# A vision tower with attention and routed experts: value matmuls of two steps issued together, per-head bookkeeping done for two heads at a time

## The chip, the cores and the metric

The program runs on one core of a Trainium2 chip. The metric is the device time of one execution in microseconds, the median of three runs. Its engines are TensorE (PE in the rows; PEld is its weight load), VectorE (DVE), ScalarE (ACT), GpSimd (POOL) and SyncE (SP, which here only issues transfers).

## The reference

Eight images of 1024 tokens with 29 features are embedded to 128 channels, a class token is put in front (1025 tokens), and two attention layers follow, each with 8 heads of 16 channels. The second one is followed by a mixture of 64 experts, two per token, with a capacity.

```
x1 = layernorm(x)
q, k, v = x1 @ wq, x1 @ wk, x1 @ wv                       # 8 heads of 16 channels
p = softmax(einsum('bqhd,bkhd->bhqk', q, k) * dh ** -0.5)
x = x + einsum('bhqk,bkhd->bqhd', p, v).reshape(B, S, H) @ wo
x2 = layernorm(x)
probs = softmax(x2 @ wr);  gate_v, gate_i = top_k(probs, 2)
# tokens go to their experts' slots, gelu(buf @ w1 + b1) @ w2 + b2, and back
```

All arithmetic is in float32.

## The kernel before, in words

There are 16 attentions (8 images, 2 layers), and the kernel gives each a *slot*. A slot goes over 8 heads and, in a head, over 8 chunks `c` of 128 tokens: 64 *steps* `t`. In a step TensorE runs four matmuls of 512 columns and one block of value matmuls:

- two *maximum* matmuls (L455) of the head three ahead, scores with the query on the partitions; VectorE reduces each to its row maximum (L890). They use three PSUM banks in turn, so the matmul of number `u` waits until the reduction of number `u - 3` is done (`bank_free`).
- two *score* matmuls (L472) of the head itself, with the key on the partitions; ScalarE takes the exponential of each (L818) into one of four buffers `pr[t % 4]`. They too use three banks in turn.
- the *values* (L482) of the step before: four matmuls of 256 columns side by side in four column strips of the array, added up over the 8 chunks in one bank, `psV`. In the trace each is two instructions.

A maximum matmul and a score matmul use different halves of the array's rows and run beside each other.

Per head there is bookkeeping. `row_maxima` (L894) joins the maxima of the chunks, `class_key` (L899) and `class_exp` (L711) treat the class token's key, `turn_maxima` (TensorE L461, "tm") transposes the maxima so that SyncE can put them as a row into the stacked queries; with that row the score matmul itself subtracts the maximum. At a head's end ScalarE copies the value sums (`take_values`, L727), `turn_values` (TensorE L489 and L490, "tv") transposes them back, and VectorE splits off the denominators (L907, L909), takes reciprocals (L914) and divides (L919). GpSimd adds the class token's part (`class_share`, L1302).

Beside that, each slot does *chores* for its neighbours: it finishes the attention before (ct0, ct1: transposes of the context, L565; oc, o0, o1: output projection, L571) and prepares the next one (e0, e1: embedding, L502; norm0, norm1: normalisation on ScalarE, L715; stat0, stat1: statistics on VectorE, L927; nt0, nt1: transposes, L508; q0, q1, k0, k1: projections, L516, whose high half ScalarE and whose low half VectorE takes, L763 and L980; ntc, qc, ck, cc, cq0, cq1, cexp, pt, co, cf: the class token; v0, v1, vc: values). Two slots of four carry embedding and routing as well.

The order is written out by hand in a table, `STEP`: at which of the 64 steps a chore is issued. On TensorE a chore comes after the score and value matmuls of its step, on VectorE one step later, between the two reductions of that step. All chores and transposes share one PSUM bank, `psX`, in the order that `turns` makes of the table; each waits until the one before it has been copied out (`xfree`). Engines work through their own lists in order and wait on semaphores.

Of the kernel before, what the change touches and what calls it, by code (L numbers as in the profile page):

```python
# [16 lines left out]
P = 128  # L17
D = 128
H = 8
C = D // H  # L20
B = 8
# [15 lines left out]
def later(n):  # L37
# [16 lines left out]

# [3 lines left out]

# [1 line left out]

    "xa": 40, "xb": 42, "xc": 44, "lga": 45, "lgb": 46, "rmaxa": 46, "rmaxb": 47, "rexp": 50, "ridxa": 48,
    "ridxb": 49, "roha": 50, "rohb": 51, "posa": 55, "posb": 56, "rred": 58, "routa": 59, "routb": 60, "routc": 61,
}
FINISH = ("tv7", "ct0", "ct1", "oc", "o0", "o1")
# [6 lines left out]
def turns(k, prev, nxt):  # L71
# [7 lines left out]
    order += [(NC * h + 1, 0, "tm%d" % (h + 2)) for h in range(H) if nxt or h + 2 < H]  # L79
    order += [(NC * h + 3, 0, "tv%d" % (h - 1)) for h in range(1, H)]  # L80

# [5 lines left out]
PROLOGUE = list(EMBED + PREPARE) + ["tm0", "tm1"]  # L87
# [35 lines left out]
def build(nc, x, cls_tok, pe, tokW, wq1, wk1, wv1, bq1, bk1, bv1, wo1, bo1,  # L123
# [3 lines left out]
    with ctx:  # L127
# [67 lines left out]
        mT = sb("mT", [NC, 2, P], F32R)  # L195
# [5 lines left out]
        den = sb("den", [P, 2, NC, H])  # L201
# [51 lines left out]
        xm = psX[0:NC, 0:P]  # L253
        xav = psX[:, 0:2 * P]
# [47 lines left out]
        def _(sp):  # L302
# [15 lines left out]
            for h in range(H):  # L318

                p0 = HALF * (h % 2) + GRP  # L320
                sp.dma_start(kst[p0:p0 + 1, h // 2, :].bitcast(F32), mT[:, 0, :].bitcast(F32)).then_inc(s["minus"], 16)
# [19 lines left out]
            def maxima_rows(h):  # L341

                for i in range(2):
                    p0 = HALF * i + GRP
                    sp.dma_start(qst[p0:p0 + 1, h // 2, :].bitcast(F32),
                                 mT[:, i, :].bitcast(F32)).then_inc(s["mrow%d" % i], 16)

            def sp_slot(z):
# [5 lines left out]
                sp.wait_ge(s["xfree"], z.turn("tm3") + 1)  # L354
                maxima_rows(2)
# [5 lines left out]
                sp.wait_ge(s["xfree"], z.turn("tm5") + 1)  # L361
                maxima_rows(4)
# [4 lines left out]
                sp.wait_ge(s["xfree"], z.turn("tm7") + 1)  # L367
                maxima_rows(6)
                if z.nxt:
# [3 lines left out]
                    sp.wait_ge(s["xfree"], z.turn("tm9") + 1)  # L373
# [13 lines left out]
            sp.wait_ge(s["xfree"], z.turn("tm1") + 1)  # L387
# [49 lines left out]
        def _(pe_):  # L437
# [20 lines left out]
            def turn_maxima(z, n, h, name):  # L458
                turn(z, name)
                pe_.wait_ge(s["mr"], n * H + h + 1)  # L460
                pe_.transpose(xm, mr[:, h, :].bitcast(F32), ident[:, :]).then_inc(s["xfull"], 1)  # L461
# [95 lines left out]
            def finish(z, name):  # L557

                a, w = (z.k - 1) % 4 // 2, (z.k - 1) % 2
                turn(z, name)  # L560
                if name in ("ct0", "ct1"):
                    i = int(name[2])
                    pe_.wait_ge(s["ctx"], H * z.n)
# [76 lines left out]
            for h in range(3):  # L640
# [3 lines left out]
                if h < 2:  # L644
                    turn_maxima(z, 0, h, "tm%d" % h)
# [816 lines left out]
```

## Time and profile before

| | |
|---|---|
| three runs | 2866.26, 2855.58, 2850.81 us; median 2855.58 |
| profiled execution | 2853.66 us, its span 2851.9 us |
| TensorE busy | 2325.0 us, 82% of the span |
| VectorE busy | 1900.2 us, 67% |
| ScalarE busy | 1614.0 us, 57% |
| GpSimd busy | 729.8 us, 26% |
| mean granted TensorE clock | 0.917 of full speed |

Busy time counts an instruction from start to end, so two that overlap on one engine count once, and a matmul's end is modelled: a busy TensorE is not one at its peak. The numbers in a row after `|` are busy time, the mean length of one, and the idle time of the engine just before such instructions with what ended it.

### The profile page before, as it was taken

How to read it: one execution, taken by the hardware profiler on the slowest of the kernel's cores; microseconds unless marked ns; L12 is line 12 of the kernel's file. 1: busy time of each engine (PE TensorE's matmuls, PEld its weight loads, DVE VectorE, ACT ScalarE, POOL GpSimd, SP SyncE). 2: the span in 40 equal slices, each digit the busy share in tenths (PEclk: the TensorE clock that was granted, in tenths of full speed). 3: DMA queues.
4: the chain of work that ended last, by engine and by line, in shares of the span. 5: the costliest groups of instructions: out<-in, count | busy, mean ns of one | idle time of the engine just before them, and what ended most of it. 6: DMA issues, size and time to landing. Idle time of an engine off the chain costs nothing.

```text
span 2851.9 us, 59587 instructions
## 1 busy us (share of the span) xinstructions
PE 2325.0 (82%) x17992; PEld 1259.4 (44%) x17992; DVE 1900.2 (67%) x4529; ACT 1614.0 (57%) x3289; POOL 729.8 (26%) x1090
## 2 busy tenths in 40 slices
PE   3878999999899999989999998999944999999000
PEld 2323334344333434433343443333423999999000
DVE  2867888887888888787888878788732444444122
ACT  1357777667677766667776666777721444444000
POOL 1152010342401034240103334010243111111766
PEclk9999999999999999999999999999966999999555
DMA  1363202121120212112021211202002555554442
GB/s 36 66 168 86 36 13 49 32 42 37 31 36 13 49 27 40 32 33 35 14 48 25 40 32 30 35 13 43 14 14 75 156 156 156 157 157 141 100 99 66
DMA packets 142013, 173.47 MB, mean 61 GB/s; under 512 B 27831, under 2 KB 101058, under 8 KB 141744
## 3 DMA queue, kind: packets, MB, share of 16 engines
q1 hardware_dynamic: 122288, 122.76, 19.5%
q0 software_dynamic: 19456, 47.37, 6.2%
q8 instruction: 138, 2.26, 0.3%
q14 instruction: 131, 1.07, 0.1%
HBM read 71.26 MB, written 51.91 MB: 43 GB/s over the span
## 4 chain that ended last, share of the span: by engine, by line
PE 42%; issue 30%; POOL 11%; DVE 11%; ACT 3%; SPq 2%; DMA 1%; DVEq 0%; POOLq 0%; ACTq 0%
PE ps L455 10%; PE ps L684 8%; PE psV L482 7%; DVE mxu L890 4%; POOL slots_in L1330 3%; PE ps L674 3%; PE ps L675 2%; PE ps L676 2%; PE psX L516 2%; POOL G L1397 1%; SPq L338 1%; POOL N L1397 1%; POOL sm L1264 1%; PE psX L666 1%; ACT pr L818 1%
## 5 line engine op out<-in xcount | busy, mean ns | idle before, releaser
L890 DVE TENSOR_REDUCE mxu<-ps 128x1 f32<-128x512 f32 x2048 | 1335.3, 683 | 346.1 <-PE ps L455 334.2
L818 ACT ACTIVATE pr<-ps 128x512 f32<-128x512 f32 x2048 | 1114.7, 594 | 396.1 <-PE ps L472 374.6
L455 PE MATMUL ps<-kst,qst 64*128 64x512 f32 x2048 | 821.4, 477 | 30.8 <-DVE mxu L890 10.2
L472 PE MATMUL ps<-qst,kst 64*128 64x512 f32 x2048 | 823.7, 471 | 25.3 <-ACT pr L818 14.8
L482 PE MATMUL psV<-pr,vt 128*32 128x256 f32 x8192 | 682.5, 406 | 7.2 <-ACT avs L727 4.1
L455 PEld LDWEIGHTS ps<-kst,qst 64*128 64x128 f32 x2048 | 336.7, 194 | 378.4 <-DVE mxu L890 276.0
L472 PEld LDWEIGHTS ps<-qst,kst 64*128 64x128 f32 x2048 | 335.4, 191 | 46.5 <-ACT pr L818 34.0
L482 PEld LDWEIGHTS psV<-pr,vt 128*32 128x32 f32 x8192 | 165.7, 110 | 371.4 <-issue 249.3
L1302 POOL TENSOR_TENSOR Ut<-vcb,pck 128x128 f32<-128x128 f32 x128 | 51.3, 410 | 853.6 <-ACT pck L711 837.5
L684 PE MATMUL ps<-ctxT,pr 128*128 128x128 f32 x2048 | 238.9, 275 | 0.0
L684 PEld LDWEIGHTS ps<-ctxT,pr 128*128 128x128 f32 x2048 | 236.1, 192 | 1.4
L1191 DVE TENSOR_TENSOR hb<-ps,x 128x512 f32<-128x512 f32 x64 | 44.3, 692 | 260.7 <-PE ps L684 260.7
L862 ACT ACT_TABLE_LOAD x32 | 41.1, 1283 | 291.2 <-PE ps L676 291.2
L1381 POOL DMA_DIRECT2D slots_out<-hb x64 | 48.2, 753 | 417.1 <-DVE hb L1191 398.5
L862 ACT ACTIVATE pr<-ps,b1t 128x512 f32<-128x512 f32 x256 | 153.2, 697 | 0.4
L1330 POOL DMA_INDIRECT slots_in<-x,sidx x144 | 140.8, 978 | 46.1 <-issue 46.1
L674 PE MATMUL ps<-kh,qh 128*128 128x512 f32 x256 | 116.1, 454 | 1.4
L675 PE MATMUL ps<-kh,ql 128*128 128x512 f32 x256 | 102.4, 400 | 0.0
L676 PE MATMUL ps<-kl,qh 128*128 128x512 f32 x256 | 102.0, 399 | 0.0
L1251 POOL TENSOR_TENSOR sm<-st 128x9 f32<-128x9 f32 x32 | 6.8, 212 | 322.9 <-DVE st L927 321.6
L674 PEld LDWEIGHTS ps<-kh,qh 128*128 128x128 f32 x256 | 79.7, 311 | 11.4 <-ACT pr L862 10.9
L675 PEld LDWEIGHTS ps<-kh,ql 128*128 128x128 f32 x256 | 81.0, 316 | 0.1
(222 smaller groups left out, 2592.1 us busy)
## 6 DMA issues: line engine op xcount, KB each, us to landing
qst<-qh SPq DMA_DIRECT2D x256, 64.0 KB
kst<-kh SPq DMA_DIRECT2D x256, 64.0 KB
slots_in<-G POOLq DMA_DIRECT2D x64, 256.0 KB, 5.0
N<-slots_in SPq DMA_DIRECT2D x64, 256.0 KB, 4.3
nT<-in_w SPq DMA_DIRECT2D x64, 256.0 KB, 4.4
ctxT<-in_w SPq DMA_DIRECT2D x64, 256.0 KB, 2.7
slots_out<-hb POOLq DMA_DIRECT2D x64, 256.0 KB, 3.8
qst<-ql SPq DMA_DIRECT2D x128, 64.0 KB
```

What stands on the lines that cost most here:

```text
L455: pe_.matmul(ps[:, 3 + u % 3, :], qst[half, h // 2, c * P:(c + 1) * P], kst[half, h // 2, 512 * i:512 * i + 512], start=True, stop=True).t ...
L472: pe_.matmul(ps[:, u % 3, :], kst[half, h // 2, c * P:(c + 1) * P], qst[half, h // 2, 512 * i:512 * i + 512], start=True, stop=True).then_ ...
L482: mm = pe_.matmul(psV[32 * j:32 * j + 32, 0:256], vt[:, w, c, h, :], pr[:, t % 4, 256 * j:256 * j + 256], start=(c == 0), stop=(c == NC - 1))
L516: mm = pe_.matmul(psX[:, :], (wq if name[0] == "q" else wk)[:, a, :], nT[:, 1 + 4 * i:5 + 4 * i, :].rearrange("p c s -> p (c s)"), start=T ...
L674: pe_.matmul(ps[:, f, :], w1h[i][:, f:F:FC], xh[i], start=True, stop=False)
L675: pe_.matmul(ps[:, f, :], w1l[i][:, f:F:FC], xh[i], start=False, stop=False)
L676: pe_.matmul(ps[:, f, :], w1h[i][:, f:F:FC], xl[i], start=False, stop=True).then_inc(s["hp"], 1)
L684: mm = pe_.matmul(ps[:, 4 + i, c * P:(c + 1) * P], hid[i][:, f, c * P:(c + 1) * P], w2t[i][:, f, :], start=(f == 0), stop=(f == FC - 1))
L818: act.activation(pr[:, t % 4, 512 * i:512 * i + 512], ps[:, (2 * t + i) % 3, :], ACT.Exp, scale=SCALE).then_inc(s["exp"], 1)
L862: act.activation(hid[i][:, f, :], ps[:, f, :], ACT.Gelu_apprx_tanh, bias=b1t[:, f, bass.ds(e, 1)]).then_inc(s["gl"], 1)
L890: dve.tensor_reduce(mxu[:, w, h, c, i:i + 1], ps[:, 3 + u % 3, :], AX_X, ALU.max).then_inc(s["p1u"], 1)
L1330: pool.indirect_dma_start(out=slots_in, out_offset=bass.IndirectOffsetOnAxis(ap=sidx[:, c, k:k + 1], axis=0), in_=x2[:, c, :], in_offset=N ...
```

## The change

In an odd step no value matmuls are issued; after the scores of an even step come those of the two steps before it. The bookkeeping is done once for two heads: one reduction, subtraction, exponential, transpose and copy of maxima for a pair, one group of four value transposes, one reciprocal and one division. The split of value sums and the class share stay one instruction per head but are done in one place. The denominators are stored head by head. The tails and waits are counted in pairs (`HP` = 4), "tm" and "tv" are numbered by pair, and the table `STEP` is new: a line or two of it stand in the diff.

```diff
-    "tv7": 2, "ct0": 3, "ct1": 4, "oc": 5, "o0": 6, "o1": 7,
+    "oc": 1, "tv3": 2, "ct0": 5, "ct1": 6, "o0": 7, "o1": 8,
...
-    "nt0": 24, "nt1": 26, "q0": 28, "q1": 29, "k0": 31, "k1": 32, "ntc": 34, "qc": 36, "ck": 38,
+    "nt0": 26, "nt1": 28, "q0": 30, "q1": 31, "k0": 33, "k1": 34, "ntc": 36, "qc": 37, "ck": 39,
...
-            def turn_values(z, n, h, name):
+            def turn_values(z, n, p, name):
                 turn(z, name)
-                pe_.wait_ge(s["avs"], n * H + h + 1)
-                pe_.transpose(xav[:, 0:P], avs[:, h % 2, 0:P], ident[:, :])
-                pe_.transpose(xav[:, P:2 * P], avs[:, h % 2, P:2 * P], ident[:, :]).then_inc(s["xfull"], 1)
+                pe_.wait_ge(s["avs"], n * H + 2 * p + 2)
+                for j in range(4):
+                    mm = pe_.transpose(psX[:, j * P:(j + 1) * P], avs[:, j // 2, (j % 2) * P:(j % 2 + 1) * P],
+                                       ident[:, :])
+                mm.then_inc(s["xfull"], 1)
...
-                        if c >= 1:
-                            values(n, w, h, c - 1)
-                        elif h >= 1:
-                            values(n, w, h - 1, NC - 1)
-                        elif z.prev:
-                            values(z.n - 1, 1 - w, H - 1, NC - 1)
-                        if c == 1 and h + 2 < H:
-                            turn_maxima(z, n, h + 2, "tm%d" % (h + 2))
...
-                        if c == 3 and h >= 1:
-                            turn_values(z, n, h - 1, "tv%d" % (h - 1))
...
+                        for back in (2, 1) if c % 2 == 0 else ():
+                            if c >= 2:
+                                values(n, w, h, c - back)
+                            elif h >= 1:
+                                values(n, w, h - 1, NC - back)
+                            elif z.prev:
+                                values(z.n - 1, 1 - w, H - 1, NC - back)
+                        p = h // 2
+                        if c == 1 and h % 2 == 1 and p + 1 < HP:
+                            turn_maxima(z, n, p + 1, "tm%d" % (p + 1))
...
+                        if c == 3 and h % 2 == 0 and p >= 1:
+                            turn_values(z, n, p - 1, "tv%d" % (p - 1))
...
-            def row_maxima(n, w, h):
-                dve.wait_ge(s["p1u"], UNITS * n + (TAKEN_0 + U_HEAD * (h + 1)))
-                dve.tensor_reduce(mr[:, h, :], mxu[:, w, h, :, :], AX_X, ALU.max).then_inc(s["mr"], 1)
+            def row_maxima(n, w, p):
+                dve.wait_ge(s["p1u"], UNITS * n + (TAKEN_0 + U_HEAD * (2 * p + 2)))
+                dve.tensor_reduce(mr[:, 2 * p:2 * p + 2, :], mxu[:, w, 2 * p:2 * p + 2, :, :], AX_X,
+                                  ALU.max).then_inc(s["mr"], 1)
...
-            def weigh(z, w, h, name):
+            def weigh(z, w, p, name):
                 dve.wait_ge(s["xfree"], z.turn(name) + 1)
-                dve.reciprocal(den[:, w, :, h], den[:, w, :, h]).then_inc(s["rden"], 1)
+                dve.reciprocal(den[:, w, 2 * p:2 * p + 2, :], den[:, w, 2 * p:2 * p + 2, :]).then_inc(s["rden"], 1)
```

On TensorE, in the first slot, three steps with a maxima transpose before (L455 maximum, L472 score, L482 value matmuls, L461 the transpose):

```order
L482 MATMUL psV<-pr,vt 32x256 x4
L455 MATMUL ps<-kst,qst 128x512
L472 MATMUL ps<-qst,kst 128x512
L455 MATMUL ps<-kst,qst 128x512
L472 MATMUL ps<-qst,kst 128x512
L482 MATMUL psV<-pr,vt 32x256 x4
L461 MATMUL psX<-ident,mr 8x128
```

and the same place now (L456, L474, L484, L462 are the same four):

```order
L484 MATMUL psV<-pr,vt 32x256 x8
L456 MATMUL ps<-kst,qst 128x512
L474 MATMUL ps<-qst,kst 128x512
L456 MATMUL ps<-kst,qst 128x512
L474 MATMUL ps<-qst,kst 128x512
L462 MATMUL psX<-ident,mr 16x128
L456 MATMUL ps<-kst,qst 128x512
L474 MATMUL ps<-qst,kst 128x512
L456 MATMUL ps<-kst,qst 128x512
L474 MATMUL ps<-qst,kst 128x512
L484 MATMUL psV<-pr,vt 32x256 x8
```

The values of a step no longer stand between its scores and the next ones: four maximum matmuls follow each other, with the transpose between the second and the third.

On TensorE, between the two query projections q0 and q1 (L516) before:

```order
L516 MATMUL psX<-nT,wq 128x512
L455 MATMUL ps<-kst,qst 128x512
L472 MATMUL ps<-qst,kst 128x512
L455 MATMUL ps<-kst,qst 128x512
L472 MATMUL ps<-qst,kst 128x512
L482 MATMUL psV<-pr,vt 32x256 x4
L516 MATMUL psX<-nT,wq 128x512
```

and now (L520 is the projection):

```order
L520 MATMUL psX<-nT,wq 128x512
L456 MATMUL ps<-kst,qst 128x512
L474 MATMUL ps<-qst,kst 128x512
L456 MATMUL ps<-kst,qst 128x512
L474 MATMUL ps<-qst,kst 128x512
L520 MATMUL psX<-nT,wq 128x512
```

q1 follows q0 with one step's scores between and no values; for the key projections, whose second one now stands in an even step, both value blocks lie between.

## Rows read from the trace of the kernel before

**Rows 1.** The page: busy us (share of the span) xinstructions; the chain that ended last.

```profile
PE 2325.0 (82%) x17992; PEld 1259.4 (44%) x17992; DVE 1900.2 (67%) x4529; ACT 1614.0 (57%) x3289; POOL 729.8 (26%) x1090
...
PE 42%; issue 30%; POOL 11%; DVE 11%; ACT 3%; SPq 2%; DMA 1%; DVEq 0%; POOLq 0%; ACTq 0%
```

**Rows 2.** Score matmuls (L472): duration ns min/median/max, first and last start us.

```profile
L472 PE MATMUL ps<-qst,kst x2048: 383/493/793, 113.0 to 2088.1; 64*128 64x512 f32 x187
```

**Rows 3.** Two slots: us, busy us (count) per engine, granted clock, DMA share, GB/s.

```profile
365.21:484.40 119.19, 109.78 (x903) 46.81 (x903) 97.47 (x224) 88.98 (x188) 10.97 (x32) 0.97 0.17 30
484.40:613.85 129.45, 117.47 (x965) 51.90 (x965) 109.60 (x281) 88.00 (x187) 35.75 (x53) 0.95 0.17 32
```

**Rows 4.** Groups by line, whole execution: busy us, mean ns | idle before, releaser.

```profile
L890 DVE TENSOR_REDUCE mxu<-ps 128x1 f32<-128x512 f32 x2048 | 1335.3, 683 | 346.1 <-PE ps L455 334.2 <-issue 1.2
L818 ACT ACTIVATE pr<-ps 128x512 f32<-128x512 f32 x2048 | 1114.7, 594 | 396.1 <-PE ps L472 374.6 <-PE psV L482 2.5 <-issue 0.5
...
L482 PE MATMUL psV<-pr,vt 128*32 128x256 f32 x8192 | 682.5, 406 | 7.2 <-ACT avs L727 4.1 <-ACT pr L818 0.4
L455 PEld LDWEIGHTS ps<-kst,qst 64*128 64x128 f32 x2048 | 336.7, 194 | 378.4 <-DVE mxu L890 276.0 <-issue 57.9 <-DMA kst<-kl 7.6
...
L508 PE MATMUL psX<-ident,N 128*128 128x128 f32 x128 | 22.3, 300 | 26.1 <-ACT N L715 25.2 <-ACT nT L752 0.7
...
L894 DVE TENSOR_REDUCE mr<-mxu 128x8 fp32r<-128x24 f32 x128 | 21.5, 168 | 0.1
...
L565 PE MATMUL psX<-ident,U 128*128 128x128 f32 x128 | 20.5, 283 | 15.3 <-DVE U L919 14.6 <-ACT ctxT L787 0.7
```

**Rows 5.** Timeline of a step without chores: start us, length us, engine, line.

```profile
1009.41 0.50 PE L455 MATMUL ps<-kst,qst 64*128 64x512 f32 x1
...
1009.75 0.39 PE L455 MATMUL ps<-kst,qst 64*128 64x512 f32 x1
...
1010.08 0.64 PE L482 MATMUL psV<-pr,vt 128*32 128x256 f32 x8
...
1010.65 0.50 PE L455 MATMUL ps<-kst,qst 64*128 64x512 f32 x1
```

**Rows 6.** Timeline around a waiting reduction and a waiting matmul.

```profile
1000.98 0.50 PE L455 MATMUL ps<-kst,qst 64*128 64x512 f32 x1
...
1001.51 0.69 DVE L890 TENSOR_REDUCE mxu<-ps 128x1 f32<-128x512 f32 x1 [1.08 <-PE ps L455]
...
1003.39 1.27 DVE L890 TENSOR_REDUCE mxu<-ps 128x1 f32<-128x512 f32 x2
...
1003.70 0.27 PE L461 MATMUL psX<-ident,mr 128*8 128x128 f32 x1
...
1004.12 0.49 PE L472 MATMUL ps<-qst,kst 64*128 64x512 f32 x1
...
1004.72 0.50 PE L455 MATMUL ps<-kst,qst 64*128 64x512 f32 x1
1004.76 0.60 ACT L818 ACTIVATE pr<-ps 128x512 f32<-128x512 f32 x1 [0.48 <-PE ps L472]
...
1004.80 0.49 PE L472 MATMUL ps<-qst,kst 64*128 64x512 f32 x1
1005.22 0.16 PEld L482 LDWEIGHTS psV<-pr,vt 128*32 128x32 f32 x8 [0.24 <-issue]
```

**Rows 7.** Timeline of the two embedding chores e0 and e1.

```profile
1012.07 0.96 PEld L502 LDWEIGHTS psX<-tokw,xT 29*128 29x128 f32 x8 [0.41 <-issue]
...
1015.36 0.37 PE L502 MATMUL psX<-tokw,xT 29*128 29x128 f32 x1 [0.90 <-DVE hb L962]
```

**Rows 8.** Timeline of the chore ct1 and the step behind it.

```profile
492.93 0.42 PEld L565 LDWEIGHTS psX<-ident,U 128*128 128x128 f32 x4 [0.41 <-issue]
...
493.52 0.49 PE L455 MATMUL ps<-kst,qst 64*128 64x512 f32 x1
```

**Rows 9.** One step, from values to values, just after rows 7 (columns as rows 3).

```profile
1018.18:1020.34 2.16, 2.16 (x15) 0.70 (x13) 1.97 (x5) 1.47 (x4) 0.00 (x0) 0.50 0.00 0
```

More of the change, by code:

```diff
@@ L78, in turns @@
     order = [(STEP[n], 1, n) for n in names]
-    order += [(NC * h + 1, 0, "tm%d" % (h + 2)) for h in range(H) if nxt or h + 2 < H]
-    order += [(NC * h + 3, 0, "tv%d" % (h - 1)) for h in range(1, H)]
+    order += [(2 * NC * p + NC + 1, 0, "tm%d" % (p + 1)) for p in range(HP) if nxt or p + 1 < HP]
+    order += [(2 * NC * p + 3, 0, "tv%d" % (p - 1)) for p in range(1, HP)]
     rank = {n: i for i, n in enumerate(FINISH + EMBED + PREPARE + ROUTE)}
@@ L559, in finish @@
                 a, w = (z.k - 1) % 4 // 2, (z.k - 1) % 2
+                if name == "tv3":
+                    turn_values(z, z.n - 1, HP - 1, name)
+                    return
                 turn(z, name)
@@ L643, in _ @@
                         maxima(0, h, c, i)
-                if h < 2:
-                    turn_maxima(z, 0, h, "tm%d" % h)
+                if h == 1:
+                    turn_maxima(z, 0, 0, "tm0")
             slots(pe_, pe_slot)
             z = Outside(2 * B)
-            values(z.n - 1, 1, H - 1, NC - 1)
-            turn_values(z, z.n - 1, H - 1, "tv7")
-            for name in FINISH[1:]:
+            for back in (2, 1):
+                values(z.n - 1, 1, H - 1, NC - back)
+            for name in FINISH:
                 finish(z, name)
@@ L717, in normalise, with turn_maxima @@
                 return ins
-            def turn_maxima(z, n, h, name):
+            def turn_maxima(z, n, p, name):
                 act.wait_ge(s["xfull"], z.turn(name) + 1)
-                if h >= 2 or later(n):
-                    act.wait_ge(s["mrow%d" % (h % 2)], 16 * (n * (H // 2) + h // 2))
-                act.activation(mT[:, h % 2, :], xm, ACT.Copy).then_inc(s["xfree"], 1)
+                if p >= 1 or later(n):
+                    for r in range(2):
+                        act.wait_ge(s["mrow%d" % r], 16 * (n * HP + p))
+                act.activation(mT[:, :], xm, ACT.Copy).then_inc(s["xfree"], 1)
             def take_values(n, h):
@@ L844, in _ @@
                 prepare(z, name)
-            for h in range(2):
-                turn_maxima(z, 0, h, "tm%d" % h)
-                class_exp(0, h)
+            turn_maxima(z, 0, 0, "tm0")
+            class_exp(0, 0)
             slots(act, act_slot)
@@ new lines, in class_key, with split_values @@
+            def class_key(n, w, p):
+                dve.wait_ge(s["mr"], n * HP + p + 1)
+                dve.tensor_tensor(pck[:, 2 * p:2 * p + 2, :], mxu[:, w, 2 * p:2 * p + 2, :, 2],
+                                  mr[:, 2 * p:2 * p + 2, :].bitcast(F32), ALU.subtract).then_inc(s["pd"], 1)
+            def split_values(z, n, w, p, name):
+                dve.wait_ge(s["xfull"], z.turn(name) + 1)
+                dve.wait_ge(s["ut"], n * HP + p + 1)
+                for i in range(2):
+                    h = 2 * p + i
+                    dve.tensor_tensor(U[:, w, :, h, :].rearrange("p (j i) e -> p j i e", i=2),
+                                      xav[:, i, :, :, 0:C],
+                                      Ut[:, :, h, :].rearrange("p (j i) e -> p j i e", i=2), ALU.add)
+                    ins = dve.tensor_tensor(den[:, w, h, :].rearrange("p (j i) -> p j i", i=2), xav[:, i, :, :, C],
+                                            pck[:, h, :].rearrange("p (j i) -> p j i", i=2), ALU.add)
+                ins.then_inc(s["xfree"], 1)
@@ L1143, in _ @@
                         maxima(0, 0, h, c, i)
-                if h < 2:
-                    row_maxima(0, 0, h)
-                    class_key(0, 0, h)
+                if h == 1:
+                    row_maxima(0, 0, 0)
+                    class_key(0, 0, 0)
             slots(dve, dve_slot)
             z = Outside(2 * B)
-            split_values(z, z.n - 1, 1, H - 1, "tv7")
-            weigh(z, 1, H - 1, "tv7")
-            divide(z.n - 1, 1, H - 1)
-            for name in ("oc", "o0", "o1", "stat0a", "stat0b", "stat0c"):
+            finish(z, "oc")
+            split_values(z, z.n - 1, 1, HP - 1, "tv3")
+            weigh(z, 1, HP - 1, "tv3")
+            divide(z.n - 1, 1, HP - 1)
+            for name in ("o0", "o1", "stat0a", "stat0b", "stat0c"):
                 finish(z, name)
@@ L1367, in _ @@
             norm_next(Outside(-1))
-            for h in range(2):
-                class_share(0, 0, h)
+            class_share(0, 0, 0)
             slots(pool, pool_slot)
```

158 lines of the change are left out of this document (77 added, 81 removed), and 8 rows, old and new, of the table STEP.

## The prediction

> **What bounds the kernel now.** I read the page first: TensorE is busy 82% of the span, VectorE 67%, ScalarE 57%, GpSimd 26%, and the chain that ended last is 42% TensorE and 30% issue time [rows 1]. The edit touches the attention stretch, from the first score matmul at 113 us to the last at 2088 [rows 2]: 16 slots of 64 steps. So I then cut that into slots: one without routing takes 119.19 us with TensorE busy 109.78, VectorE 97.47, ScalarE 88.98; one with embedding and routing takes 129.45 with 117.47, 109.60 and 88.00 [rows 3]. TensorE is nearly full; VectorE stands some 10 us behind it per slot. The grouped rows say how the two meet: 2048 row-maximum reductions on VectorE, 683 ns each, and 2048 exponentials on ScalarE, 594 ns each, both idle before them mostly until TensorE had a result [rows 4]. Both read PSUM through three banks apiece, so TensorE can be at most three matmuls ahead of either.
>
> The timeline then gives the unit. A step with no chore is two maximum matmuls beside two score matmuls, then one block of value matmuls: it starts at 1009.41, its values at 1010.08, the next step at 1010.65 [rows 5]. That is 0.67 us for the score phase, 0.57 for the value block, 1.24 for the step, 2.48 for two, and TensorE does not pause in it. What a slot takes above 64 x 1.24 = 79 us is chores and waits.
>
> **Part 1: value matmuls of two steps together.** 512 blocks lose an entry and an exit of their own. TensorE's own need for a pair of steps: the second pair of matmuls in a phase ends 0.23 after the first (1009.91, 1010.14 [rows 5]), so four pairs take 0.67 + 2 x 0.23 = 1.13. Two value blocks in a row are not in the trace. Their bounds: 0.57 for the second, as when it stands alone, and 0.41, the mean of a single one of its matmuls [rows 4]. The nearest row is eight 128-column halves in a row, whose loads take 0.96 [rows 7], 0.11 from one to the next once the last load's 0.18 is taken off; a value block streams four such lengths, so I take 0.45. The pair then needs 1.13 + 0.57 + 0.45 = 2.15 against 2.48: 0.33 less.
>
> But four maximum matmuls now come without a value block between them, and there are three banks. The fourth waits until VectorE has reduced the first. From the trace [rows 6]: matmul start to reduction start 0.53 (1000.98, 1001.51); the reduction 0.68 [rows 4]; its end at 1004.66 to the released matmul at 1004.72, 0.05. So the fourth starts 1.26 after the first. Its score matmul follows 0.08 later (1004.72, 1004.80), the values 0.42 after that (1005.22), and they take 0.57 + 0.45. Sum: 0.53 + 0.68 + 0.05 + 0.08 + 0.42 + 1.02 = 2.78 from pair to pair. ScalarE's path through its three banks is no longer: 0.64 to the exponential (1004.12, 1004.76 [rows 6]), then 0.59. So a pair without chores becomes 0.30 longer, not 0.33 shorter. Over 512 pairs: **+154 us**; with the bounds of the second block +133 to +215.
>
> **Part 2: chores in the gap.** In that pair TensorE stands still for 2.78 - 2.15 = 0.63. A chore after an odd step's scores lies in this gap: with a chore of length c the values start at 0.67 + c + 0.67, blocked they start at 1.26 + 0.08 + 0.42 = 1.76, so c up to 0.42 is free. After an even step it follows the values and costs all of c, as every chore did before. Per slot: the maxima transposes took 0.42 each (1003.70 to 1004.12 [rows 6]); four of eight go, four stand after odd steps: 3.4 saved. Four 128-column transposes in a row take 0.59 (492.93 to 493.52 [rows 8]), two so 0.37; eight twos were 3.0, and the four fours cost 0.17 after odd steps (three) and 0.59 after an even one (tv3): 1.9 saved. Eleven other chores stand after odd steps (oc, ct0, o0, q1, k0, qc, ck, vc, cq0, co, cf); nine I put at 0.42 or more, two at 0.2: 4.2 saved. Sum 9.5 per slot, x 16: **-152 us**; bounds 0 (the gap is filled by VectorE's own work and no chore hides) and -170.
>
> **Part 3: the calendar.** ct0 stood one step behind the last value transpose and waited 14.6 us in all for the division; it now has three steps: **-14.6**. nt0 and nt1 waited 25.2 us for ScalarE's normalisation [rows 4]; they move two steps while it moves one: half, **-12.6**. q1 now follows q0 with no value block between, so its wait for VectorE grows by 0.57 x 16 = 9; k1 has two value blocks ahead of it instead of one, 0.45 x 16 = 7 less: **+2**. Behind k1 a maxima transpose used to wait for k1's low half; now a value transpose does, with one value block less ahead: 0.57 x 16, **+9**. The rest of the table shifts by a step or two on the same engines, at 0.
>
> **Part 4: the other engines.** 64 reductions of 168 ns go on VectorE [rows 4], and as many subtractions and reciprocals, exponentials and copies. The doubled forms are not in the trace; each lies between one and two of the single form, so the reductions give 0 to 11 us, and the three kinds on VectorE, were each as long, 0 to 33. VectorE has 22 us idle in the shorter slot [rows 3], which hides most: **-5**. The split of two heads now stands in one step; the pair's gap on VectorE (2.78 less four reductions at 0.59 to 0.68, [rows 6] two in 1.27) covers it in part, and it takes the time of two before: 0. ScalarE's copy of the maxima waits for both row transfers of the pair before, issued 16 steps earlier; behind it stand the exponentials, but the wait is long over. GpSimd's class share of the second pair now stands behind the layer-norm arithmetic of the slot's start; it is needed 36 steps in, and GpSimd is idle three quarters of the time [rows 1]. SyncE issues the same transfers. All at 0; if GpSimd's cover were gone, the split of that pair would wait once per slot.
>
> Sum: 2853.66 (the profiled execution, of which 2851.9 is span) + 154 - 152 - 14.6 - 12.6 + 2 + 9 - 5 = 2834. The median of the runs is 1.9 above the profiled one, so: **2837 us**.
>
> **The rivals.**
> *The bank wait falls where somebody waits already.* In the shorter slot a pair takes 119.19 / 32 = 3.7, not 2.48, and part of the excess is VectorE's chores, beside which the wait of part 1 costs nothing, since the reductions are late anyway. If that holds for half the pairs, 77 of the 154 go: 2760. For it: the loads of the maximum matmuls already stood 276 us behind VectorE [rows 4]. Against: a chore of TensorE lets VectorE catch up, and the loop then starts anew with its full 2.78. If TensorE's 0.33 came through whole it would be 512 x 0.33 = 169, so 2685. The Trainium skill (Perfetto Trace Analysis, Identifying Performance Opportunities) says that gains generally come from the most contended engine, which here would be TensorE and give that last number; the rows on the three banks are why I don't take it.
> *The granted clock falls more often.* The place is the gap of 0.63 in each pair. At the lower level (1.2 GHz) a step takes 2.16, with a clock of 0.50 from end to end [rows 9], against 1.24 at 2.4 GHz [rows 5]; just before, TensorE had waited 0.90 us for an evacuation [rows 7]. The slots have mean clocks of 0.97 and 0.95 [rows 3], so some 8% of the stretch runs at the lower level. If that share doubles, 8% of 1975 us more is slow and 0.92 of each 2.16 is lost: 67 us, 2904. It decides from half of that on. For it: TensorE's work falls to 77% of a chore-free pair. Against: many pairs before had gaps too and kept the clock. The Trainium skill (TensorE: Matmul & The Clock Gate, "A second HAM failure mode: psum-queue depth-cycling") describes such a swing between the levels in a kernel that idled briefly between groups while it went round its banks; no run here shows it yet.
>
> **How the numbers follow.** Balance as summed (2805 to 2875): 0.42. Bank wait covered (below 2805): 0.28. Clock, or chores that do not hide (above 2875): 0.30. What a measurement of this kernel can tell from no change is 0.5%, 14 us around 2855.58. Of the first case half is faster, a third the same, the rest slower: faster 0.21 + 0.28 = 0.49, same 0.15, slower 0.06 + 0.30 = 0.36. The range that leaves out 2 in 10 runs from 2750, just under the covered case, to 2925, somewhat above the clock case; 2805 to 2875 is the first case's own.
>
> **What would show it.** In the changed profile a pair without chores should last 2.78, its fourth maximum matmul starting 1.26 after the first, released by VectorE: at 2.5 or less, part 1 is wrong. A maxima transpose after an odd step should not lengthen its pair. The waits of ct0 and nt0 should be small, that of q1 longer. TensorE's busy share should fall and its waits for reductions rise. The mean clock of a slot should stay at 0.95 to 0.97; below 0.94 the second rival holds. A time below 2760 or above 2910 would make the balance itself wrong.

## The result, and the profile after

The changed kernel takes 2957.99 us (median of 4 runs, 2950.51 to 2959.09) against 2859.43 for the kernel before on the same chip: ratio 1.0341 (95% interval 1.0305 to 1.0376), 99 us slower. The forecast was 2837, its range ended at 2925. The profiled execution took 2950.51, its span is 2948.8.

In the new listing L456 is the maximum matmul, L474 the score, L484 the values, L899 the row-maximum reduction, L827 the exponential. The page of the kernel after, busy time and chain, to be read against [rows 1]:

```profile
PE 2329.0 (79%) x17928; PEld 1373.1 (47%) x17928; DVE 1864.8 (63%) x4273; ACT 1588.0 (54%) x3161; POOL 727.3 (25%) x1090
...
PE 34%; issue 34%; POOL 16%; DVE 8%; SPq 3%; DMA 2%; ACT 2%; POOLq 0%; DVEq 0%; ACTq 0%
```

VectorE and ScalarE have less to do (1900.2 to 1864.8, 1614.0 to 1588.0). TensorE is busy as long as before (2325.0 and 2329.0), though it runs fewer matmuls. The attention stretch by windows, first the kernel before (from first to last score matmul; columns as in [rows 3]):

```profile
113.02:2087.79 1974.77, 1793.33 (x14681) 772.39 (x14680) 1601.96 (x3865) 1399.33 (x2958) 472.15 (x785) 0.96 0.20 39
```

and after, with the two slots that answer to [rows 3]:

```profile
112.09:2189.48 2077.39, 1795.53 (x14615) 884.65 (x14614) 1566.79 (x3610) 1373.40 (x2832) 467.49 (x781) 0.92 0.19 36
373.12:495.68 122.56, 107.36 (x900) 53.16 (x900) 95.91 (x208) 86.92 (x181) 10.74 (x32) 0.96 0.17 29
495.68:632.44 136.76, 117.76 (x961) 59.97 (x961) 106.16 (x265) 87.44 (x181) 34.85 (x53) 0.94 0.17 31
```

The stretch is 102.6 longer, so the whole loss lies in it, and it is TensorE's idle time that grew, from 181.4 to 281.9. Its mean granted clock fell from 0.96 to 0.92. The clock has two levels in the trace, so I add up the stretches granted at 0.50 and call that *low-clock time*: 171 us of the attention before, 318 after. By the prediction's price (0.92 of each 2.16, so 0.43 of the time is lost) 147 us more cost about 63. Busy time stayed the same all the same, so about as much work was spared; experiment 9 shows the two apart. Groups of the kernel after (whole execution; busy, mean ns | idle just before, and for what), against [rows 4]:

```profile
L899 DVE TENSOR_REDUCE mxu<-ps 128x1 f32<-128x512 f32 x2048 | 1309.6, 683 | 457.9 <-PE ps L456 454.0
L827 ACT ACTIVATE pr<-ps 128x512 f32<-128x512 f32 x2048 | 1097.3, 596 | 449.1 <-PE ps L474 435.6
...
L456 PEld LDWEIGHTS ps<-kst,qst 64*128 64x128 f32 x2048 | 357.2, 199 | 497.3 <-DVE mxu L899 373.5
```

VectorE's idle time before reductions rose from 346.1 to 457.9, and the maximum matmul's weight loads stand 373.5 behind VectorE, before 276.0. Each waits more for the other, and neither is full. A list by line of the kernel after shows which waits TensorE's own matmuls have (same columns, more releasers; `<-ACT pr L827 49.4` is 49.4 us of idle time that ended with an exponential):

```profile
L474 PE MATMUL ps<-qst,kst 64*128 64x512 f32 x2048 | 854.5, 485 | 58.1 <-ACT pr L827 49.4 <-issue 8.6
L456 PE MATMUL ps<-kst,qst 64*128 64x512 f32 x2048 | 841.8, 486 | 104.7 <-DVE mxu L899 69.6 <-DMA kst<-kl 26.5 <-issue 1.9
...
L492 PE MATMUL psX<-ident,avs 128*128 128x128 f32 x256 | 43.7, 295 | 18.3 <-DVE kl L994 17.6 <-DVE G L1026 0.4
...
L520 PE MATMUL psX<-nT,wq 128*128 128x512 f32 x64 | 37.9, 676 | 19.9 <-DVE ql L994 19.2 <-ACT nT L761 0.7
L520 PE MATMUL psX<-nT,wk 128*128 128x512 f32 x64 | 37.9, 676 | 5.8 <-DVE kl L994 3.1 <-DVE ql L994 1.6
...
L512 PE MATMUL psX<-ident,N 128*128 128x128 f32 x128 | 27.9, 356 | 11.7 <-ACT N L723 11.1 <-ACT nT L761 0.7
...
L572 PE MATMUL psX<-ident,U 128*128 128x128 f32 x128 | 21.4, 291 | 2.3 <-DVE U L933 1.6 <-ACT ctxT L796 0.7
L462 PE MATMUL psX<-ident,mr 128*16 128x128 f32 x64 | 18.8, 293 | 29.5 <-DVE hb L1029 10.3 <-DVE G L1029 9.1 <-DVE csc L1000 8.8
...
L553 PE MATMUL psX<-vt,pcT 128*32 128x128 f32 x256 | 12.1, 314 | 18.8 <-DVE pcT L1002 18.8
```

and the same list of the kernel before, for lines that the rows ahead of the prediction do not have:

```profile
L472 PE MATMUL ps<-qst,kst 64*128 64x512 f32 x2048 | 823.7, 471 | 25.3 <-ACT pr L818 14.8 <-DMA qst<-mT 10.4
L455 PE MATMUL ps<-kst,qst 64*128 64x512 f32 x2048 | 821.4, 477 | 30.8 <-DVE mxu L890 10.2 <-DMA kst<-kl 7.5 <-issue 2.7
...
L516 PE MATMUL psX<-nT,wk 128*128 128x512 f32 x64 | 37.9, 676 | 13.6 <-DVE kl L980 11.9 <-DVE ql L980 1.6
L516 PE MATMUL psX<-nT,wq 128*128 128x512 f32 x64 | 37.9, 676 | 16.3 <-DVE ql L980 11.8 <-DVE den L909 3.8 <-ACT nT L752 0.7
L461 PE MATMUL psX<-ident,mr 128*8 128x128 f32 x128 | 36.5, 285 | 13.8 <-DVE kl L980 11.1 <-DVE mr L894 2.6
...
L549 PE MATMUL psX<-vt,pcT 128*32 128x128 f32 x256 | 13.4, 341 | 5.3 <-DVE pcT L988 5.3
```

The waits on which the prediction put a price came as priced: ct0's (L572) went from 14.6 to 1.6, that of the chores nt0 and nt1 (L512) from 25.2 to 11.1, q's for VectorE grew from 11.8 to 19.2, k's fell from 11.9 to 3.1, and the 11.1 behind k1 passed from the maxima transpose to the value transpose as 17.6. The bank wait, 10.2 to 69.6, is part 1. What nobody priced is the rest: the score matmul's wait for exponentials rose from 14.8 to 49.4, the maximum matmul's for a DMA of stacked keys from 7.5 to 26.5, and the maxima transpose (L462) and the chore co (L553) now wait 27 (the 11.1 left aside) and 13.5 more for VectorE to empty the bank `psX`.

Two places of the timeline of the kernel after show the first two. At step 40 of a slot, ck (L530) has ended and the next maximum matmul is the first of the next attention:

```profile
855.09 0.60 SPq L339 DMA_DIRECT2D kst<-kl  x1
855.15 0.26 PE L530 MATMUL psX<-bdp,ql 128*128 128x16 f32 x1
855.80 1.38 SPq L331 DMA_DIRECT2D qst<-zrow  x2
...
857.60 0.49 PE L456 MATMUL ps<-kst,qst 64*128 64x512 f32 x1 [2.20 <-DMA kst<-kl]
...
858.75 1.93 PE L484 MATMUL psV<-pr,vt 128*32 128x256 f32 x16
```

In this slot TensorE stands still for 2.20 us (in the others for 0.8 to 1.9, the first and the last left aside) until keys have landed, whose last transfer SyncE issued 2.5 us before; the value blocks right behind it take 1.93, at full clock 1.07. The projections moved two steps later, the step that reads their result did not. And at step 26, ahead of nt0:

```profile
824.24 1.26 ACT L723 ACTIVATE N<-G,sm 128x128 f32<-128x128 f32 x3
...
825.39 1.07 ACT L827 ACTIVATE pr<-ps 128x512 f32<-128x512 f32 x2
...
826.02 0.50 PE L474 MATMUL ps<-qst,kst 64*128 64x512 f32 x1 [1.01 <-ACT pr L827]
```

Normalisations stand between two exponentials of ScalarE, and the score matmul waits 1.01 for the exponential behind them; in the step before it waited 1.27. Behind these two places lies most of the new low-clock time: steps 26 to 28 have 68 us of it, before 3, and steps 39 to 42 have 100, before 47.

### The profile page after: what moved, and what is told of

The parts are those of the page before. It is cut to its first block, busy times and chain, and to the rows that moved or that the text cites. A ratio compares the mean times of both kernels' runs of the same rounds, so it can differ in the third digit from the quotient of the medians.

```text
span 2948.8 us, 58454 instructions
## 1 busy us (share of the span) xinstructions
PE 2329.0 (79%) x17928; PEld 1373.1 (47%) x17928; DVE 1864.8 (63%) x4273; ACT 1588.0 (54%) x3161; POOL 727.3 (25%) x1090
## 3 DMA queue, kind: packets, MB, share of 16 engines
q1 hardware_dynamic: 122288, 122.76, 18.9%
q14 instruction: 124, 1.02, 0.1%
## 4 chain that ended last, share of the span: by engine, by line
PE 34%; issue 34%; POOL 16%; DVE 8%; SPq 3%; DMA 2%; ACT 2%; POOLq 0%; DVEq 0%; ACTq 0%
PE ps L691 8%; PE ps L456 7%; PE psV L484 6%; POOL slots_in L1349 4%; DVE mxu L899 4%; SPq L339 3%; PE ps L681 3%; PE ps L682 2%; PE ps L683 2%; POOL sm L1280 2%; PE psX L520 2%; POOL G L1415 1%; POOL N L1415 1%; PE psX L673 1%; PE ps L474 1%
## 5 line engine op out<-in xcount | busy, mean ns | idle before, releaser
L899 DVE TENSOR_REDUCE mxu<-ps 128x1 f32<-128x512 f32 x2048 | 1309.6, 683 | 457.9 <-PE ps L456 454.0
L827 ACT ACTIVATE pr<-ps 128x512 f32<-128x512 f32 x2048 | 1097.3, 596 | 449.1 <-PE ps L474 435.6
L456 PE MATMUL ps<-kst,qst 64*128 64x512 f32 x2048 | 841.8, 486 | 104.7 <-DVE mxu L899 69.6
L474 PE MATMUL ps<-qst,kst 64*128 64x512 f32 x2048 | 854.5, 485 | 58.1 <-ACT pr L827 49.4
L484 PE MATMUL psV<-pr,vt 128*32 128x256 f32 x8192 | 601.1, 415 | 0.0
L456 PEld LDWEIGHTS ps<-kst,qst 64*128 64x128 f32 x2048 | 357.2, 199 | 497.3 <-DVE mxu L899 373.5
L474 PEld LDWEIGHTS ps<-qst,kst 64*128 64x128 f32 x2048 | 359.0, 198 | 94.8 <-ACT pr L827 80.8
L484 PEld LDWEIGHTS psV<-pr,vt 128*32 128x32 f32 x8192 | 224.2, 115 | 265.0 <-issue 114.6
L1328 POOL TENSOR_TENSOR ohs<-oh 128x576 bf16<-128x576 f32 x8 | 11.2, 1404 | 343.5 <-DVE oh L1057 343.5
```

The source lines that it names most:

```text
L456: pe_.matmul(ps[:, 3 + u % 3, :], qst[half, h // 2, c * P:(c + 1) * P], kst[half, h // 2, 512 * i:512 * i + 512], start=True, stop=True).t ...
L474: pe_.matmul(ps[:, u % 3, :], kst[half, h // 2, c * P:(c + 1) * P], qst[half, h // 2, 512 * i:512 * i + 512], start=True, stop=True).then_ ...
L484: mm = pe_.matmul(psV[32 * j:32 * j + 32, 0:256], vt[:, w, c, h, :], pr[:, t % 4, 256 * j:256 * j + 256], start=(c == 0), stop=(c == NC - 1))
L827: act.activation(pr[:, t % 4, 512 * i:512 * i + 512], ps[:, (2 * t + i) % 3, :], ACT.Exp, scale=SCALE).then_inc(s["exp"], 1)
L899: dve.tensor_reduce(mxu[:, w, h, c, i:i + 1], ps[:, 3 + u % 3, :], AX_X, ALU.max).then_inc(s["p1u"], 1)
```

## The experiments

Each is compared with the kernel before, run on the same chip; its median was 2858.5 to 2860.8 on all of them, so experiments can be set beside each other to some 2 us. Steps count from 0 to 63 in a slot; low-clock time is that of the attention stretch. Of the edits the main lines are shown, with `...` where lines are left out.

**1. The changed kernel with values in every step.** The new table and the head pairs stay.

```diff
-                        for back in (2, 1) if c % 2 == 0 else ():
-                            if c >= 2:
-                                values(n, w, h, c - back)
...
+                        if c >= 1:
+                            values(n, w, h, c - 1)
...
```

> The changed kernel with one part undone: each step's value matmuls are issued after the next step's scores again; the work for two heads at a time and the new calendar stay. Theory 1 (the merged values cost nothing net by themselves; the loss of about 97 us is TensorE's clock, which was at its lower level for 320 us of the attention stretch instead of 170, plus a wait for the stacked keys at step 40, 19 us): value blocks fill part of the waits, the clock falls less often, the key wait stays: 2880 to 2910, low-clock time about 220 us. Theory 2 (the merged values carry the whole loss, 0.30 us in each of 512 pairs, and chores hide nothing): 2958 - 154 or so, 2800 to 2840. Theory 3 (the calendar and the work in pairs of heads carry it): no change, 2940 to 2960.

2933.14 us, ratio 1.0248 (1.0207 to 1.0289), low-clock time 300. Without the merged values the loss is still 72 of 99: the larger part is not theirs. The time lies between the ranges of theories 1 and 3; theory 2 is out.

**2. The kernel before with merged values alone.**

```diff
-                        if c >= 1:
-                            values(n, w, h, c - 1)
...
+                        for back in (2, 1) if c % 2 == 0 else ():
+                            if c >= 2:
+                                values(n, w, h, c - back)
...
```

> The kernel before with one part alone: value matmuls of two steps after the scores of the even step; heads one at a time, old calendar. Theory 1: +154 for the three banks, about -160 for chores that now stand in the gap after odd steps, some clock on top: 2855 to 2910. Theory 2: 2853 + 100 to 154, 2955 to 3005. Theory 3: no change, 2845 to 2870.

2882.02, ratio 1.0079 (1.005 to 1.0108): 21 slower, low-clock time 178, as good as before (171). So the pauses that the merging brings do not lower the clock. Two lines of this kernel (list by line):

```profile
L455 PE MATMUL ps<-kst,qst 64*128 64x512 f32 x2048 | 828.8, 478 | 54.7 <-DVE mxu L892 39.4 <-DMA kst<-kl 7.3 <-issue 1.2
...
L461 PE MATMUL psX<-ident,mr 128*8 128x128 f32 x128 | 36.5, 285 | 31.9 <-DVE kl L982 19.6 <-ACT nT L756 5.0 <-ACT nT L754 3.2
```

The bank wait is there (39.4 against 10.2), the wait for keys is not, and the transposes in `psX` wait more already.

**3. Normalisation, transposes and projections of the changed kernel two steps earlier.**

```diff
-    "e0": 12, "e1": 14, "stat1a": 17, "stat1b": 18, "stat1c": 20, "norm1a": 23, "norm1b": 24, "norm1c": 26,
-    "nt0": 26, "nt1": 28, "q0": 30, "q1": 31, "k0": 33, "k1": 34, "ntc": 36, "qc": 37, "ck": 39,
+    "e0": 12, "e1": 14, "stat1a": 17, "stat1b": 18, "stat1c": 18, "norm1a": 21, "norm1b": 22, "norm1c": 24,
+    "nt0": 24, "nt1": 26, "q0": 28, "q1": 29, "k0": 31, "k1": 32, "ntc": 36, "qc": 37, "ck": 39,
```

> The changed kernel with its token transposes and the q and k projections two steps earlier (nt0 24, nt1 26, q0 28, q1 29, k0 31, k1 32, their statistics and normalisation with them), as in the calendar before; the rest as changed. Theory 1: the wait of the maximum matmuls of step 40 for the stacked keys (0.8 to 2.2 us in each of 14 slots) goes, and with it most of the 22 low-clock windows at steps 39 and 40: 2905 to 2935. If that wait is covered by something else: 2950 to 2965.

2903.78, ratio 1.0139 (1.0103 to 1.0174), low-clock time 259. 54 of the 99 are gone with the calendar of ten chores:

```profile
L474 PE MATMUL ps<-qst,kst 64*128 64x512 f32 x2048 | 843.2, 479 | 60.5 <-ACT pr L827 47.0 <-issue 13.5
L456 PE MATMUL ps<-kst,qst 64*128 64x512 f32 x2048 | 834.2, 481 | 86.7 <-DVE mxu L899 67.2 <-DMA kst<-kl 7.0 <-issue 3.3
```

The time is a little better than theory 1's range. The wait for keys is back at 7.0, that for exponentials (47.0) stays: nt0 took it along to step 24, and steps 24 to 26 now have 87 us of the low-clock time. As in the new table nt0 stands two steps behind norm1b here, in the table before one; whether that makes this wait no run tried by itself.

**4. The changed kernel with its waits filled.** Matmuls of 128x256 whose result nobody reads, ahead of the maximum matmuls that wait: two at steps 25 and 26, three at step 40. In the trace each is two instructions of 0.38 us, together 218 and 63.5 us of TensorE work.

```diff
+FILL = {(25, 1): 2, (26, 1): 2, (40, 0): 3}
...
+                for _ in range(fill):
+                    pe_.matmul(ps[:, 3 + u % 3, 0:256], ident[:, :], pe_t[:, 0:2, :].rearrange("p c d -> p (c d)"),
+                               start=True, stop=True)
...
```

> The changed kernel with more work: matmuls whose result nobody reads are put in front of three maximum matmuls where TensorE waits (two of 256 columns each at steps 25 and 26, three at step 40), some 3.1 us of extra TensorE work a slot, 50 us in all. If the clock decides (theory 1): fewer low-clock windows at steps 26, 39 and 40 (41 of 94 before), and the time does not rise, 2915 to 2955. If the waits alone decide and the clock follows something else: low-clock time as before, 2955 to 3005.

2908.78, ratio 1.017 (1.0143 to 1.0197): 49 faster with more work, and below theory 1's range. The stretch by windows:

```profile
111.59:2146.81 2035.22, 1788.63 (x14833) 898.33 (x14832) 1568.30 (x3610) 1369.96 (x2832) 467.60 (x781) 0.96 0.19 37
```

The clock is at 0.96 as before, low-clock time 147 instead of 318, and even with the 218 instructions added TensorE is busy for 7 us less (1788.63 against 1795.53). That the clock falls behind these waits, and is a cost of its own, is shown.

**5. Head pairs alone, on the old table.** Against the changed kernel: values as in experiment 1, and the table of before, with tv3 at step 2 (two rows shown).

```diff
-    "oc": 1, "tv3": 2, "ct0": 5, "ct1": 6, "o0": 7, "o1": 8,
+    "tv3": 2, "ct0": 3, "ct1": 4, "oc": 5, "o0": 6, "o1": 7,
...
-    "nt0": 26, "nt1": 28, "q0": 30, "q1": 31, "k0": 33, "k1": 34, "ntc": 36, "qc": 37, "ck": 39,
+    "nt0": 24, "nt1": 26, "q0": 28, "q1": 29, "k0": 31, "k1": 32, "ntc": 34, "qc": 36, "ck": 38,
...
```

> The kernel before with the other part alone: row maxima, sums, divisions and transposes for two heads at a time, each step's values issued after the next step's scores, and the calendar before (tv3 in the place of tv7). Theory 1 (the new calendar made TensorE wait and its clock fall; the work in pairs of heads is a gain): some 2.3 us of TensorE time a slot less (3.4 - 1.7 for the maxima, 0.6 for the values), 2810 to 2845, low-clock time at or under the 171 us of before. Theory 3 (the work in pairs carries the loss, by longer chains on VectorE): 2890 to 2935.

2833.15, ratio 0.992 (0.9891 to 0.995): faster than both. Low-clock time 167.

**6. Experiment 5 with the new table's first rows.**

```diff
-    "tv3": 2, "ct0": 3, "ct1": 4, "oc": 5, "o0": 6, "o1": 7,
-    "stat0a": 7, "stat0b": 8, "stat0c": 9, "norm0a": 13, "norm0b": 14, "norm0c": 15,
+    "oc": 1, "tv3": 2, "ct0": 5, "ct1": 6, "o0": 7, "o1": 8,
+    "stat0a": 8, "stat0b": 9, "stat0c": 10, "norm0a": 13, "norm0b": 14, "norm0c": 15,
...
```

> As the run heads_in_pairs_only, and the first rows of the new calendar with it (oc 1, tv3 2, ct0 5, ct1 6, o0 7, o1 8, stat0 at 8 to 10), the rest of the calendar as before. Theory 1: the wait of ct0 for the division goes, another 10 to 15 us: 2800 to 2835. If the moved projections of the output fall on VectorE's statistics instead: no gain over that run.

2850.4, ratio 0.997 (0.9955 to 0.9984): a miss, 17 slower than experiment 5. ct0's wait did go, 22.0 to 1.6. But low-clock time rose from 167 to 208, most of it at steps 15 to 17, and by the prediction's price those 41 us are worth 17, the whole loss. Taking a wait away did not shorten the slot; what came late instead I did not isolate.

**7 and 8. Half the PSUM reads**, in the changed kernel and in that of before: half of the maxima and of the exponentials is left out (here the reduction; the exponential likewise).

```diff
-                dve.tensor_reduce(mxu[:, w, h, c, i:i + 1], ps[:, 3 + u % 3, :], AX_X, ALU.max).then_inc(s["p1u"], 1)
+                dve.tensor_reduce(mxu[:, w, h, c, i:i + 1], ps[:, 3 + u % 3, 0:256], AX_X, ALU.max).then_inc(s["p1u"], 1)
...
```

> The changed kernel in which VectorE's maxima and ScalarE's exponentials take only 256 of each 512 columns (half of the maxima and exponentials is left out). If three banks set the pair (theory 1): the fourth maximum matmul starts 0.53 + 0.35 + 0.05 = 0.93 after the first instead of 1.26, a chore-free pair takes 2.45 instead of 2.79; the time falls by well over 60 us, to 2790 to 2890. If the pair is set by TensorE itself (two value blocks in a row, or their entry): 2.79 stays, and the time falls only by chores, under 50 us.

> The kernel before with the same half of the maxima and exponentials left out. Theory 1: two chore-free steps stay at 2.48, since TensorE sets them; the time falls by 20 to 70 us, less than in the changed kernel. If the evacuations set the pair here as well: 2.1 to 2.3 for two steps and a larger fall.

After: 2815.85, ratio 0.9851 (0.982 to 0.9883), 142 less. Before: 2704.41, ratio 0.9462 (0.9431 to 0.9492), 155 less, more than expected. So the totals do not tell the theories apart, since chores too wait behind reductions in both. The chore-free pair does. Timeline of the changed kernel first as it is:

```profile
864.29 0.49 PE L456 MATMUL ps<-kst,qst 64*128 64x512 f32 x1
...
865.57 0.49 PE L456 MATMUL ps<-kst,qst 64*128 64x512 f32 x1 [0.32 <-DVE mxu L899]
...
866.08 1.07 PE L484 MATMUL psV<-pr,vt 128*32 128x256 f32 x16
...
867.08 0.50 PE L456 MATMUL ps<-kst,qst 64*128 64x512 f32 x1
```

then with half reads, where a reduction takes 418 ns instead of 683:

```profile
946.91 0.50 PE L456 MATMUL ps<-kst,qst 64*128 64x512 f32 x1
...
947.93 0.50 PE L456 MATMUL ps<-kst,qst 64*128 64x512 f32 x1
...
948.43 1.07 PE L484 MATMUL psV<-pr,vt 128*32 128x256 f32 x16
949.43 0.18 PEld L456 LDWEIGHTS ps<-kst,qst 64*128 64x128 f32 x1 [0.41 <-issue]
```

The fourth maximum matmul starts 1.28 after the first, then 1.02: 0.26 less for a reduction 0.265 shorter. The pair lasts 2.79, then 2.52. Two chore-free steps of the kernel before keep their length with half reads: 776.85, 778.08 and 779.31, so 2.46 where [rows 5] give 2.48. In the list by line of the changed kernel with half reads the bank wait is gone, and the wait for keys is not:

```profile
L456 PE MATMUL ps<-kst,qst 64*128 64x512 f32 x2048 | 797.0, 476 | 49.1 <-DMA kst<-kl 35.7 <-issue 5.5
```

The wait for the third bank is thus shown. Low-clock time stays at 317: the fall of the clock does not hang on this wait.

**9. Both code changes on the old table**: experiment 5 with the values of the changed kernel.

```diff
-                        if c >= 1:
-                            values(n, w, h, c - 1)
...
+                        for back in (2, 1) if c % 2 == 0 else ():
+                            if c >= 2:
+                                values(n, w, h, c - back)
...
```

> The changed code whole (values of two steps together and head pairs) with the order table of the kernel before (tv3 at step 2, everything else where it was). It fills the fourth place: heads alone on the old table 2833, values alone on the old table 2882, both on the new table 2958. Theory 1 (the new calendar makes new waits, and the clock falls behind them; the two code changes only add up): 2833 + 22 = 2855, range 2840 to 2880, so the new calendar alone is worth some 100 of the loss; low-clock time in the attention stretch near 170 to 200 us, against 318. Theory 2 (the merged values and the head pairs collide, whatever the table): 2910 to 2960.

2886.65, ratio 1.0101 (1.0062 to 1.014), low-clock time 205. It is nearer to theory 1, but above its range: the two code changes do not just add up.

| | values each step | values of two steps |
|---|---|---|
| kernel before | 2859 | 2882.02 |
| head pairs, old table | 2833.15 | 2886.65 |
| head pairs, new table | 2933.14 | 2957.99 |

On the old table the head pairs gain 27 alone and nothing with merged values (5 more, within the intervals). The line that changes most is the bank wait, here 81.9 against 39.4 in experiment 2:

```profile
L474 PE MATMUL ps<-qst,kst 64*128 64x512 f32 x2048 | 830.7, 474 | 28.8 <-issue 15.6 <-ACT pr L827 10.3
L456 PE MATMUL ps<-kst,qst 64*128 64x512 f32 x2048 | 827.1, 477 | 98.9 <-DVE mxu L899 81.9 <-DMA kst<-kl 8.6 <-issue 3.4
...
L462 PE MATMUL psX<-ident,mr 128*16 128x128 f32 x64 | 18.3, 286 | 9.7 <-ACT nT L763 5.0 <-ACT nT L761 3.2 <-DVE mr L903 1.3
```

VectorE's work for two heads comes in one piece, and a maximum matmul behind it must wait for the reduction behind it. That it is this piece I infer; no run took it apart. The new table costs 100 with single values and 71 with merged ones.

What these 71 are made of the windows show, since this kernel and the changed one differ in the table alone:

```profile
112.05:2129.52 2017.47, 1750.22 (x14615) 862.94 (x14615) 1565.39 (x3610) 1364.28 (x2832) 472.31 (x781) 0.95 0.19 38
```

Between the two profiled executions the stretch grows by 59.9 with the new table. TensorE is busy for 45.3 of them with the same number of matmuls, and idle for 14.6. Low-clock time grows from 205 to 318, which by the prediction's price is 48. So the table cost clock for the greater part. Of the waits it added little in sum and moved many: exponentials 10.3 to 49.4, keys 8.6 to 26.5, maxima transposes 9.7 to 29.5, and against these the bank wait 81.9 to 69.6 and ct0's 30.5 to 1.6. The code alone, against the kernel before, spares TensorE 43 us of busy time and makes it idle for 86 more, of which the bank wait is 72.

**10. Experiment 5 with thin places filled.** The unread matmuls are those of experiment 4.

```diff
+FILL = {(15, 1): 1, (16, 0): 1, (39, 1): 1, (40, 0): 1}
...
```

> The head pairs on the old table (2833) with one unread 128x256 matmul ahead of the maximum matmul at steps 15, 16, 39 and 40, four a slot, some 0.4 us each at full clock, so 26 us more of TensorE work. [...] Theory 1 (a little more TensorE work in thin places keeps the clock): low-clock time 167 falls to 100 or less, which gives back some 30 us at 0.43: net -15 to +5, so 2818 to 2838. Theory 2 (the clock there falls for another reason): low-clock time unchanged and 2845 to 2860.

2845.62, ratio 0.9958 (0.9941 to 0.9974), low-clock time 102. A miss in time, though the clock did what theory 1 said: 65 us less at the lower level give back 28, but the time is 12 above experiment 5 (their intervals overlap a little). The matmuls cost more than the 26 expected: their instructions were busy for 48.8 us in the trace. From the second slot on TensorE waits about 0.8 us or less a step at these places, so most of a filler is new work; in experiment 4 it lay inside waits of some 1 to 2 us.

**11. Experiment 3 with its waits at steps 23 and 24 filled**, again as in experiment 4.

```diff
+FILL = {(23, 1): 2, (24, 1): 2}
...
```

> The changed kernel with normalisation, transposes and projections two steps earlier (2904, low-clock 259 us, no wait for stacked keys) and two unread 128x256 matmuls before the second maximum matmul of steps 23 and 24, where the scores wait for ScalarE's normalisation. Theory 1 (clock and key wait are separate costs that add): low-clock time falls to 170 to 200 and the time to 2870 to 2895; what is left over 2855 to 2880 is other waits of the new table (e1 at step 14, 2.5 us idle a long slot against 0.9). Theory 2 (filling only helped by covering the key wait): low-clock time stays near 259 and the time at 2900 to 2930.

2876.63, ratio 1.007 (1.0042 to 1.0098), low-clock time 160. The time is in the range of theory 1, low-clock time below its 170. Experiment 3 and the filling together take back 81 of the 99 and end level with experiment 9 (2886.65; the intervals overlap). Low-clock time is 45 us lower than there, by the price some 19, and the fillers are work of their own. So the late keys and the fallen clock at nt0 are the bulk of what the new table costs, and a smaller rest can hide in this comparison.

## Why the prediction was wrong, by its own steps

**The step that failed is in part 3: "The rest of the table shifts by a step or two on the same engines, at 0", and with it part 4's "SyncE issues the same transfers. All at 0".** The new table costs 71 on the final code (2886.65 to 2957.99), where part 3 summed to -16: that is 87 of the 121 by which the forecast was missed. The transfers are the same, but those of the keys and queries queue behind k1, and their reader at step 40 stayed where it was: a shift by two steps is not free when only one side of a hand-over shifts. The -12.6 for nt0 was right as a wait of nt0 and wrong as a gain: the exponentials behind the normalisations, and so the scores, now wait instead, 49.4 against 14.8 before and 10.3 for the same code on the old table. Behind both waits the clock fell, and that is the greater part of the 71 (experiment 9). Where the stall goes next was not followed beyond the chore itself.

**The rest of the miss is in how the parts were added.** The forecast's sum is right to a microsecond (2836 with its 1.9). Parts 1, 2 and 4 sum to -3 in it; the same code on the old table is 28 slower than the kernel before. Singly the two changes give +21 and -27 (experiments 2 and 5), near that -3 in sum; together they meet in the bank wait (39.4 and 18.0 singly, 81.9 together), and that had no term. A time above 2910, the prediction said, would make the balance itself wrong, and it does.

**The second rival had the right sign, and for the clock the right size, with the wrong place.** It doubled the low-clock share and came to 2904; low-clock time went from 171 to 318. But it put the fall into the pause of 0.63 in each pair. Experiments 2 and 9 have that pause and 178 and 205; experiments 3, 4 and 11 between them take the fall away at steps 23 to 26 and 40. The prediction cited the Trainium skill (TensorE: Matmul & The Clock Gate, "A second HAM failure mode: psum-queue depth-cycling"), which tells of a kernel in which short idle stretches between groups, as it went round its banks, made the clock swing. In experiment 2 that cycling alone moved low-clock time by 7 us, so in this case pauses as short as these did not bring the swing; waits of 0.8 to 2.2 us at two places of a slot did.

**Part 1 was right for the pair without chores.** 2.78 was forecast and 2.79 is measured, the fourth maximum matmul 1.28 after the first (1.26). Its 154 over all 512 pairs no run measured by itself: few pairs of a slot are free of chores, and experiment 2 has parts 1 and 2 in one. The first rival, a wait that is covered half the time, would have put that experiment some 77 below its forecast of 2855 to 2910, and it came to 2882.

**Part 2 is right in kind, its size is open.** A pair with qc behind its odd step takes 2.86 (median of the short slots), 0.07 more than one without a chore: a small one hides. The forecast that a maxima transpose after an odd step does not lengthen its pair can't be read in the changed kernel, where none stands in a pair free of other work. In experiment 9 the one of step 57 does:

```profile
483.10 0.50 PE L456 MATMUL ps<-kst,qst 64*128 64x512 f32 x1
...
483.76 0.28 PE L462 MATMUL psX<-ident,mr 128*16 128x128 f32 x1
...
485.89 0.50 PE L456 MATMUL ps<-kst,qst 64*128 64x512 f32 x1
```

The pair lasts 2.79, as without it. Merged values alone cost 21. A term was missing: a value block between two chores used to give VectorE 0.57 to empty `psX`. The prediction charged this to q1 and to the transpose behind k1 (+9 each, measured 7.4 and 6.5), but it holds for other chores too that now follow one of an odd step: co's wait is up by 13.5 in the changed kernel, and as high on the old table (18.9). The 27 of the maxima transposes are the table's in the main: on the old table with the same code they wait 9.7, since o1 and cc do not stand in the step right before them there.

**Part 4** had the sign: head pairs alone gave -27. With merged values on the old table they gave nothing. The remark that the pair's gap on VectorE covers the split does not go well with the bank wait of 81.9, though no run isolates the split.

**The check that it named worked over the whole and not in the two slots shown:** "The mean clock of a slot should stay at 0.95 to 0.97; below 0.94 the second rival holds." The two slots have 0.96 and 0.94. The whole stretch has 0.92, and of its 15 slots ahead of the last 9 are at 0.93 or lower, where the kernel before has 2. A sign that is read per slot has to be read in all of them.

## What to carry to other kernels

When a schedule moves a chain of work, list every reader of its last result, transfers included, and move or price each; a stall that leaves the chore may come back at the next instruction of the engine that caused it. Try a code change and its new order apart before judging either: here the head pairs alone, on the old order, were worth 27 us, and that was lost in the bundle. Before merging bursts on a producer, count its buffers against the consumer's time: with three banks, four matmuls in a row cost 0.3 us a pair.

## What was not expected of the hardware

Added work made the program faster: unread matmuls inside waits of 0.8 to 2.2 us brought 49 us, since TensorE's granted clock stayed up (147 us at 0.50 instead of 318). The same filler in shorter waits kept the clock as well (102 instead of 167) and gained nothing. And the clock also fell around ck, where TensorE runs sixteen matmuls of 16 columns without a break (L528 and L530, some 0.11 us apart): in the changed kernel some 100 us of the low-clock time lie in steps 39 to 42, part of them behind the wait for keys, and some 47 us in the kernel before, which has that wait in its first slot alone (10 of the 47).
